# Attention sums stored unturned and scaled per tile; the second feed-forward run from the last tile to the first

### What does this kernel compute?

```python
x = x + 0.5 * ffn(layernorm(x))          # ffn: x @ W_exp + b, butterfly, gelu, butterfly, @ W_con + b
# attention on layernorm(x)
scores = jnp.where(causal, einsum('bhqd,bhkd->bhqk', Q, K) / sqrt(d_k), -inf)
attn = einsum('bhqk,bhkv->bhqv', softmax(scores), V)
x = x + einsum('bhsv,hdv->bsd', attn, WO)
x = x + 0.5 * ffn(layernorm(x))
```

### Which lines change?

ScalarE copies a tile's sums into one of three `OS` buffers, and the sync engine's queue stores the 17 rows of each of the four query blocks to DRAM (`o_parts`, head by head, unturned). Transposes of `OS` and the scaling after them are gone from attention. After the last head ends a tile, the values of all 16 heads for that tile are loaded with features on partitions, the denominators repeated over 16 partitions; VectorE takes the reciprocal of 128x1024 denominators and multiplies once per tile (`scaled`), which gives the left side of the WO projection without a transpose. The second feed-forward goes from tile 7 to tile 0. For tile 7 the WO projection (slots 18 to 21) and the transposes of the normalized rows (slot 28) are in the last head, with the reciprocal root of the variance made by VectorE alone.

```diff
+WO_AT, XT_AT = 18, 28
+O_BUFFERS = 3
-        OS = XN[:, 0, 0:P]
+        OS = [sb(f"OS{i}", [P, P]) for i in range(O_BUFFERS)]
@@ sync
+            def store_sums(h, j):
+                q = h * NT + (NT - 1 - j)
+                sp.wait_ge(os_ev, q + 1)
+                for qs in range(BT):
+                    t0 = j * TILE + qs * P
+                    sp.dma_start(o_parts[h, :, t0:t0 + P], OS[q % O_BUFFERS][qs * Q32:qs * Q32 + DV, :]
+                                 ).then_inc(os_out[q % O_BUFFERS], 16)
+            def load_sums(k):
+                ...
+                for h in range(H):
+                    rows = slice(h * DH % P, h * DH % P + DH)
+                    sp.dma_start(OT[k % 2][rows, h * DH // P, :], o_parts[h, 0:DH, ts]).then_inc(ld_o[k % 2], 16)
+                    sp.dma_start(SUMS[k % 2][rows, h * DH // P, :], o_parts[h, DH:DV, ts].to_broadcast([DH, TILE])
+                                 ).then_inc(ld_o[k % 2], 16)
@@ head_loads, once a tile of every head
+                    store_sums(h, j)
@@ scalar, take_sums
-                act.wait_ge(ot_ps, h * NT + (NT - 1 - j))
-                nc.scalar.activation(OS[:, :], O_SUM, ACT.Copy).then_inc(os_ev, 1)
+                if q >= O_BUFFERS:
+                    act.wait_ge(os_out[q % O_BUFFERS], 16 * BT * (q // O_BUFFERS))
+                nc.scalar.activation(OS[q % O_BUFFERS][:, :], O_SUM, ACT.Copy).then_inc(os_ev, 1)
@@ vector
-            def take_o(h, j):
-                ...
-                nc.vector.reciprocal(RC[:, :], O[:, :, DH]).then_inc(o_rc, 1)
-                ...
-                nc.vector.tensor_tensor(OA[:, j * BT:(j + 1) * BT, hs], O[:, :, 0:DH],
-                                        RC[:, :].unsqueeze(2).to_broadcast([P, BT, DH]), ALU.mult).then_inc(o_ev, 1)
+            def scaled(k):
+                dve.wait_ge(ld_o[k % 2], 16 * 2 * H * (k // 2 + 1))
+                ot, sums = OT[k % 2], SUMS[k % 2]
+                link(nc.vector.reciprocal(sums[:, :, :], sums[:, :, :]))
+                nc.vector.tensor_tensor(XT2B[:, :, :], ot[:, :, :], sums[:, :, :], ALU.mult).then_inc(ot_rdy, 1)
@@ tensor
-            def turn_sums(h, j):
-                ...
-                nc.tensor.transpose(bank(slot_bank("sums", q), P), OS[:, :], ident[:, :]).then_inc(ot_ps, 1)
@@ turn
-                    for d in chain(h, s):
-                        turn_sums(*d)
...
+                    if not more and WO_AT <= s < WO_AT + BT:
+                        if s == WO_AT:
+                            ...
+                            pe.wait_ge(ot_rdy, 1)
+                        y_blocks(Y_W0, (s - WO_AT,), XT2B, WO, DK)
+                    if not more and s == XT_AT:
+                        transposes(XN, xn_rdy, 2 * NT, seq_f2(0))
@@ the second feed-forward
-                    if b == 6 and ahead:
-                        transposes(XN2B, or_rdy, t + 1, seq_w(t + 1))
...
-            with pe.Fori(0, NT - 1) as t:
-                up2(t, True)
-                pe.wait_ge(xt_rdy, seq_w(t + 1) + 1)
+            for k in range(NT - 1):
+                up2(k)
+                pe.wait_ge(ot_rdy, k + 2)
                 y_blocks(...)
```

More of the change, by code:

```diff
@@ L22 @@
 f32r = mybir.dt.float32r
+i32 = mybir.dt.int32
 bf16 = mybir.dt.bfloat16
@@ L44 @@
 EPS = 1e-5
+RSQRT_BITS = 0x5F3759DF
 CH = [(j, c) for j in range(NT - 1, -1, -1) for c in range(j, -1, -1)]
@@ L125, in program @@
         MROW = [sb(f"MROW{i}", [PARTS * NB // 2, P]) for i in range(2)]
-        RC = sb("RC", [P, BT])
         PS = ctx.enter_context(nc.psum_tensor("PS", [P, 8 * 512], f32))
@@ L130, in bank, with tr_bank, y_bank @@
             return PS[:, b * 512:b * 512 + n]
-        def y_bank(b):
-            return bank(6 + b % 2, D)
+        def tr_bank(seq):
+            return 4 if seq == seq_f2(0) else 0
+        def y_bank(b, y=None):
+            return bank((4 if y == Y_W0 else 6) + b % 2, D)
         TURNS = []
@@ L155, in program, with wide @@
         g_ = G[:, :, :].rearrange("p a b -> p (a b)")
-        XN2B = vv[:, 0:BT * D].rearrange("p (b d) -> p b d", b=BT)
-        XT2B = vv[:, BT * D:2 * BT * D].rearrange("p (k t) -> p k t", k=DK)
+        def wide(i):
+            return oa[:, i * DK * TILE:(i + 1) * DK * TILE].rearrange("p (k t) -> p k t", k=DK)
+        OT, SUMS, XT2B = [wide(i) for i in range(2)], [wide(2 + i) for i in range(2)], wide(4)
         def fold_scratch(t):
@@ L174, in wc_block @@
             return WC[:, b, :]
+        o_parts = nc.dram_tensor("o_parts", [H, DV, S], f32).ap()
         scratch = {n: nc.dram_tensor(f"{n}_parts", [PARTS, H * DH, S], f32).ap() for n in "qk"}
@@ L190, in program @@
         xn_rdy, tr_ps, xt_rdy, xb_rdy = sem("xn_rdy"), sem("tr_ps"), sem("xt_rdy"), sem("xb_rdy")
-        or_rdy = sem("or_rdy")
+        ot_rdy = sem("ot_rdy")
+        os_out = [sem(f"os_out{i}") for i in range(O_BUFFERS)]
+        ld_o = [sem(f"ld_o{i}") for i in range(2)]
         h_ps, gelu_done, y_ps, y_ev = sem("h_ps"), sem("gelu_done"), sem("y_ps"), sem("y_ev")
@@ L206, in program @@
             sem(n) for n in ("vh_rdy", "mx_ps", "mx_red", "m_step", "m_rdy", "mt_ps", "mt_ev"))
-        os_ev, ot_ps = sem("os_ev"), sem("ot_ps")
-        o_rc, o_ev, out_done = sem("o_rc"), sem("o_ev"), sem("out_done")
+        os_ev, out_done = sem("os_ev"), sem("out_done")
         passed = [sem(f"passed_{e}") for e in ("pool", "dve", "pe", "sp")]
-        FREE_Y, FREE_H, FREE_QK, FREE_V, FREE_MX, FREE_O, FREE_PB = 2, 4, 4, 2, 2, 1, 2
+        FREE_Y, FREE_H, FREE_QK, FREE_V, FREE_MX, FREE_PB = 2, 4, 4, 2, 2, 2
         def seq_f(t):
@@ L222, in seq_p, with seq_f2, last_first @@
             return 2 * t + 2 if t < NT - 1 else 2 * NT - 1
[L224 to L228, removed]
+        def seq_f2(k):
+            return 2 * NT + k
+        def last_first(k):
+            return NT - 1 - k
         def y_w(t):
@@ L248, in program @@
         x_v = x.rearrange("(t b p) d -> t p b d", p=P, b=BT)
-        out_v = out.rearrange("(t b p) d -> t p b d", p=P, b=BT)
         def tile_blocks(t):
-            return bass.ds(t * BT, BT) if not isinstance(t, int) else slice(t * BT, (t + 1) * BT)
+            return slice(t * BT, (t + 1) * BT)
         def block_at(t, b):
-            return bass.ds(t * BT + b, 1) if not isinstance(t, int) else slice(t * BT + b, t * BT + b + 1)
+            return slice(t * BT + b, t * BT + b + 1)
         def inner_product(eng, F, link, loaded):
@@ L314, in tiles_ending @@
             return [j for j in range(NT) if LAST[j] == n]
-        def chain(h, s):
-            hh, n = (h, s - 2) if s >= 2 else (h - 1, s - 2 + NCH)
-            return [(hh, j) for j in tiles_ending(n)]
         def slot_items(h, more):
@@ L326, in slot_items @@
                         yield "max", (h + 1) * NMX + (s - LAG) * BT + qs
-                for hh, j in chain(h, s):
-                    yield "sums", hh * NT + (NT - 1 - j)
                 if s == TB_AT:
@@ L429, in _ @@
             load_slice(None, NQ, 1, NT - 1, ld_nxt[NT - 1])
+            def store_sums(h, j):
[6 more added lines that the diff above has]
+            def load_sums(k):
+                j = last_first(k)
+                q = (H - 1) * NT + k
+                sp.wait_ge(os_out[q % O_BUFFERS], 16 * BT * (q // O_BUFFERS + 1))
+                if k >= 2:
+                    sp.wait_ge(ot_rdy, k - 1)
+                ts = slice(j * TILE, (j + 1) * TILE)
+                for h in range(H):
[3 more added lines that the diff above has]
+                                 ).then_inc(ld_o[k % 2], 16)
             def head_loads(h, more):
@@ L448, in _ @@
             load_m(2 * H - 1, 1)
[L450 to L456, removed]
+            for j in range(NT - 1, -1, -1):
+                store_sums(H - 1, j)
+                if last_first(j) < 2:
+                    load_sums(last_first(j))
+            out_v = out.rearrange("(t b p) d -> t p b d", p=P, b=BT)
+            for k in range(NT):
+                if k + 2 < NT:
+                    load_sums(k + 2)
+                t = last_first(k)
+                sp.wait_ge(y_ev, ((y_f2(k) if k < NT - 1 else Y_LAST) + 1) * BT + FREE_Y)
+                sp.dma_start(out_v[t], X[:, tile_blocks(t), :]).then_inc(out_done, 16)
             sp.wait_ge(out_done, 16 * NT)
@@ L532, in _ @@
             head_masks(H - 1, False)
-            with pool.Fori(0, NT) as t:
-                add_bias(t, t + 2 * NT)
+            for k in range(NT):
+                add_bias(last_first(k), k + 2 * NT)
         @block.scalar
@@ L654, in _ @@
             turn(H - 1, False)
[L656 to L667, removed]
+            for k in range(NT - 1):
+                gelus(k + NT, y_f2(k) - 1)
+                std(k + NT + 3, slice(0, BT))
             gelus(2 * NT - 1, Y_LAST)
@@ L683, in _ @@
             dve.sem_inc(mx_red, FREE_MX)
-            dve.sem_inc(o_ev, FREE_O)
             nc.vector.memset(MXP[:, :, :], -3e38)
@@ L708, in _, with finish_stats @@
                 first_stats(t)
```

(114 more changed lines are left out.)

### What does the profiler show before the change?

The page is one execution under the profiler, slowest core; times in us unless marked ns, Lnnn a source line. Parts: engine busy times, 40 slices in busy tenths (PEclk is TensorE's granted clock), DMA queues, the critical chain, the costliest instruction groups (busy, mean ns, idle before and its releaser), DMA issues.

```text
span 2232.9 us, 59088 instructions
## 1 busy us (share of the span) xinstructions
PE 2123.4 (95%) x24152; PEld 1269.9 (57%) x24152; DVE 1674.1 (75%) x3831; ACT 1361.1 (61%) x1601; POOL 252.8 (11%) x723
## 2 busy tenths in 40 slices
PE   1699999889999999999999999999999999979999
PEld 0566665535555555555555555555555555558887
DVE  7734445467999999999999999999999997023332
ACT  2432222207787777877878778777787777843222
POOL 8200000000101101011010110101101101000000
PEclk8899999958999999999999999999999999989999
DMA  7012111121212112111111121111111110000000
GB/s 212 1 45 87 53 47 47 47 59 20 45 27 42 35 34 44 31 39 41 31 43 32 38 43 29 44 31 39 45 27 42 34 27 24 2 1 19 19 19 19
DMA packets 68721, 87.31 MB, mean 39 GB/s; under 512 B 20496, under 2 KB 35440, under 8 KB 68208
## 3 DMA queue, kind: packets, MB, share of 16 engines
q1 hardware_dynamic: 67760, 83.45, 14.7%
q0 software_dynamic: 704, 0.25, 0.1%
HBM read 62.15 MB, written 20.97 MB: 37 GB/s over the span
## 4 chain that ended last, share of the span: by engine, by line
PE 91%; DVE 5%; ACT 2%; issue 1%; SPq 1%; DMA 0%; ACTq 0%; DVEq 0%
PE PS L1038 30%; PE PS L1162 29%; PE PS L1020 12%; PE PS L1142 7%; PE PS L1011 6%; PE PS L1073 3%; PE PS L1172 2%; PE PS L977 1%; PE PS L1091 1%; DVE OA L747 1%; DVE MXP L818 1%; DVE BNS L699 1%; DVE OA L737 0%; ACT PG L573 0%; SPq L353 0%
## 5 line engine op out<-in xcount | busy, mean ns | idle before, releaser
L632 ACT ACTIVATE PG<-PS 128x1024 f32<-128x1024 f32 (+1 forms) x1152 | 1119.8, 978 | 282.2 <-PE PS L1142 237.1
L818 DVE TENSOR_REDUCE MXP<-PS 128x1 f32<-128x512 f32 x1792 | 1112.1, 686 | 48.7 <-PE PS L1038 46.2
L1038 PE MATMUL PS<-KT,QT 48*128 48x512 f32 (+3 forms) x2304 | 862.2, 441 | 8.3 <-DVE MXP L818 7.1
L1142 PE MATMUL PS<-QT,KT 50*128 50x512 f32 (+1 forms) x2304 | 812.5, 433 | 4.9 <-DMA QT<-MROW 2.8
L1162 PE MATMUL PS<-PG,VH 128*17 128x128 f32 x16896 | 727.9, 276 | 0.4 <-ACT XN L640 0.4
L1162 PEld LDWEIGHTS PS<-PG,VH 128*17 128x17 f32 x16896 | 400.9, 97 | 359.3 <-issue 283.7
L1038 PEld LDWEIGHTS PS<-KT,QT 48*128 48x128 f32 x2304 | 360.2, 186 | 302.1 <-DVE MXP L818 176.3
L1142 PEld LDWEIGHTS PS<-QT,KT 50*128 50x128 f32 x2304 | 340.9, 185 | 20.1 <-issue 19.6
L814 DVE CUSTOM_DVE_ANT_0 PS<-PS,MASK 128x128 f32<-128x128 f32 (+3 forms) x512 | 250.9, 504 | 87.5 <-PE PS L1038 87.2
L518 POOL TENSOR_SCALAR_AFFINE_SELECT PG<-PG 128x128 f32<-128x128 f32 x512 | 137.0, 292 | 1344.7 <-ACT PG L632 1343.9
L1020 PE MATMUL PS<-MD,PG 128*128 128x256 f32 x1024 | 245.1, 388 | 4.2 <-DVE X L785 3.4
(11 more groups left out here) (102 smaller groups left out, 967.8 us busy)
## 6 DMA issues: line engine op xcount, KB each, us to landing
KT<-k_parts SPq DMA_DIRECT2D x256, 64.0 KB
QT<-q_parts SPq DMA_DIRECT2D x256, 64.0 KB
q_parts<-OA SPq DMA_DIRECT2D x16, 512.0 KB, 2.7
k_parts<-OA SPq DMA_DIRECT2D x16, 512.0 KB, 2.7
KT<-k_parts SPq DMA_DIRECT2D x256, 32.0 KB
QT<-q_parts SPq DMA_DIRECT2D x256, 32.0 KB
X<-x SPq DMA_DIRECT2D x8, 512.0 KB, 5.7
out<-X SPq DMA_DIRECT2D x8, 512.0 KB, 2.9
```

What stands on the lines that cost most here:

```text
L632: nc.scalar.activation(PB[n % 2][half][:, :, q0:TILE], PS[:, half * 1024:half * 1024 + 1024].rearrange("p (k q) -> p k q", k=2)[:, :, q0:T ...
L818: nc.vector.tensor_reduce(dst, bank(b), AX.X, ALU.max).then_inc(mx_red, 1)
L1038: mm(bank(4 + qs % 2 if b is None else b, w), NQ[0:SC, (BT * j + qs) * P:(BT * j + qs + 1) * P].bitcast(f32r), NK[0:SC, c * TILE:c * TILE ...
L1142: last = mm(PS[:, (2 * half + k) * 512 + q0:(2 * half + k + 1) * 512], CK[0:SM, kb * P:(kb + 1) * P].bitcast(f32r), CQ[0:SM, j * TILE + q0 ...
```

### How long did it take before?

| | value |
|---|---|
| median of 3 runs | 2233.51 us (2232.2 to 2236.19) |
| profiled execution | 2234.69 us, span 2232.9 us |
| TensorE busy | 2123.4 us, 95% |
| VectorE busy | 1674.1 us, 75% |
| ScalarE busy | 1361.1 us, 61% |
| GpSimd busy | 252.8 us, 11% |
| chain that ended last | 91% TensorE, 5% VectorE, 2% ScalarE |

### What was expected?

The prediction took VectorE to pace the fifteen heads with maxima. It summed 45 us from tile ends, 13 us net from the seam and last head, and 7 us from loop passes to 65 us: 2168 us, range 2148 to 2198 us.

### What happened to the run time?

The edit saved 2.2% of the run time.

The changed kernel takes 2185.9 us (median; 2181.74 to 2188.22), the kernel before 2234.22 us in the same comparison: ratio 0.978, 95% interval 0.9766 to 0.9793. The profiled execution has a span of 2186.3 us against 2232.9 us, 46.6 us less. The prediction was 2168 us, with 65 us to be gained.

A forecast was written before the change was run, and what follows sets the result against it.

The forecast's parts named there:

- VectorE paces it: Fifteen heads with maxima: VectorE, not TensorE, sets the pace, its 24 row reductions back to back taking 2.46 us a slot.
- the 0.38 us of scaling: Tile ends in heads with maxima: VectorE's reciprocal and scaling leave, counted in full, 120 x 0.38 = 45 us gained.
- the 0.43 us that VectorE idles at a tile end: Wait for a maximum from TensorE, held up by the transpose and its PSUM bank; none of it counted as gain.
- its low side: Tile ends: if TensorE's share of the slot is as tight, only some 0.25 us each come free, 30 us.
- The seam, 22 us of serial work to leave the end: End of attention: 30 us from last scaling to the transposes, less 8 us for six up blocks.
- The price in the last head, 9 us: Last head: the projection, 3.7 us, eight transposes, 1 us, and a 4 us stall come back; 13 us net with the seam.
- TensorE's wait for the first scaled sums: Last head: the first projection may find its data late, after stores, loads, landing and scaling; 4 us given.
- Loop passes, 1.03 us each: Second feed-forward: seven loop passes lose 1.03 us of transposes each, 7 us gained.
- The reciprocal, 6.5 us of VectorE a pass: Loop passes of the second feed-forward: VectorE's large reciprocal hides under the up blocks; no cost counted.
- The strongest way to slower: Short tiles: a 5.4 us queue backlog holding up every head returns 81 us, 2249 us; slower by over 0.2%: chance 0.04.

### Why was the prediction right in direction and range, and wrong in its reasons?

**The main cause of the gain is TensorE's time, not VectorE's.** The change took 120 transposes of the sums out of the fifteen heads with maxima, and these heads became 36.1 us shorter (1392.4 to 1356.3 us), three quarters of the 46.6 us. With the transposes alone put back these heads took 1392.4 us again; with the reciprocals and multiplications alone put back they took 1356.8 us. The same was done on a kernel whose first output projection starts four slots later, so that TensorE never waits for it in the last head. There the whole kernel took 2170.8 us, 2173.1 us with the scaling put back and 2212.7 us with the transposes put back. The second gain, 23.3 us, is the serial work that left the seam between attention and the second feed-forward.

**The step that failed: "VectorE paces it".** The forecast saw VectorE's reductions end to end at 0.615 us with no idle time between them, and took the 0.38 us of scaling at each of 120 tile ends for the gain, 45 us. It also put the 0.43 us that VectorE idles at a tile end down to the transpose; the transpose went and 0.40 us of idle time stayed. Back-to-back work does not show who sets the pace: a reduction that is waited for and one that waits look alike when the two rates are alike. A test was in the trace of the kernel before. In the last head VectorE has no maxima at all, and a slot still takes 2.44 us (timeline, ScalarE, kernel before):

```profile
1908.01 2.18 ACT L632 ACTIVATE PG<-PS 128x1024 f32<-128x1024 f32 x2 [0.26 <-PE PS L1142]
1910.45 2.18 ACT L632 ACTIVATE PG<-PS 128x1024 f32<-128x1024 f32 x2 [0.26 <-PE PS L1142]
```

ScalarE waits for TensorE before each pair of exponentials. Two scores and eight value products make a half slot of 1.22 us on TensorE, with or without the matmuls for the maxima, which run beside the scores. VectorE's four reductions take 2.46 us, so close to the slot that its idle time of 0.4 us at a tile end was the only other sign. The forecast had priced the other reading, TensorE's 0.25 us at a tile end and 30 us in all, as its low side; measured were 36 to 42 us, or 0.30 to 0.35 us at each tile end. That the two engines' prices lie so near one another, 45 and 36 us, is luck, and it is why the time came out inside the range with the wrong engine in its largest term.

**The seam, 22 us of serial work to leave the end: right in size.** From the last copy of the sums to the first residual addition of the second projection 35.8 us became 12.5 us, 23.3 us less, of which 1.0 us belongs to that loop pass. Not all of it was work: before the change part of the seam ran at a granted clock of 0.50, where 16 projection matmuls took 6.69 us instead of 3.66 us, and by an estimate from such rows some 5 us were the clock's.

**The price in the last head, 9 us: half of what was measured.** The forecast counted 4.7 us of work moved in and 4 us for TensorE's wait for the first scaled sums. The head became 17.9 us longer. The wait was 5.3 us, near enough, although its parts were not as forecast: the 32 loads were issued every 0.46 us and not every 0.53 us, a slot took 2.44 us and not 2 us, and the reciprocal of 128x1024, which the forecast gave no size, took 6.55 us. What was left out is the clock. The granted clock fell to 0.50 in this wait and stayed there for some 20 us, at a price of about 10 us. With the projection four slots later there was neither wait nor fall, and the kernel took 15.1 us less, 2170.8 us.

The Trainium skill ("TensorE: Matmul & The Clock Gate", "What's actually happening") describes the clock as throttled at rest and released by activity. The fall behind an idle stretch agrees with this case's trace, where 5.3 us without work were followed by a granted clock of 0.50. The return is another matter: after the same kind of wait, 5.3 to 5.5 us long, it came after some 20 us in the changed kernel, after some 80 us with the scaling put back and after some 8.5 us with scaling and transposes put back, with TensorE working all that time. The measurement decides, and the return cannot be counted on at a fixed distance.

**Loop passes, 1.03 us each: right.** The forecast took eight transposes of 1.03 us in all out of each of seven passes of the second feed-forward. A pass went from 30.06 to 29.08 us. The reciprocal, 6.5 us of VectorE a pass, hides there as forecast.

**The strongest way to slower, a backlog in the sync engine's queue at short tiles, did not happen.** Stores were issued in groups of four in 1.3 to 1.5 us, not 2.1 us. With the stores in place and the transposes put back, the heads with maxima took 1392.4 us as before the change, and with the scaling put back as well 1395.4 us.

So 65 us were forecast and 48.3 us measured (46.6 in the traces): about 9 us too much for the heads with maxima, and about 9 us too little for the last head. The latter is the clock's 10 us and 1 us of waiting, less some 2 us that the eight transposes of sums gone from the last head gave (estimate, 8 x 0.25 to 0.3 us).

### What carries over to other kernels?

- Two engines that keep step do not show who leads. Look for a stretch where one of them has nothing to do: if the other's period stays, the idle one was not what held it. Then put each engine's work back alone and see which of them costs time.
- Work moved into an idle-looking stage must not make TensorE wait, even for a few microseconds. Price the wait, and then the slower clock behind it; starting four slots later was worth 15 us.
- When an experiment's whole time disagrees with every theory, split it at shared landmarks before believing it. Here VectorE's scaling put back alone made the kernel 28 us longer, and almost all of it lay in the last head, where nothing had been put back and the granted clock stayed at 0.50.

### What did the runs show of the hardware?

- The length of the stretch at a granted clock of 0.50 varied after waits of much the same length: about 8.5 us with scaling and transposes put back, 20 us in the changed kernel, and 80 us with the scaling alone put back, where it ended as the second feed-forward's up blocks began. Between the changed kernel and the last one it was worth some 27 us. It may vary between executions of one kernel as well: with the transposes alone put back, one execution took 2248.31 us at a mean granted clock of 0.960, with a stretch of over 80 us, and four took 2214.49 to 2218.78 us at 0.975 to 0.977. What sets the length was not found.
- A single transpose of 128x128 f32 between score matmuls and value products held TensorE for 0.25 us, where eight in a row took 1.03 us in the second feed-forward, 0.13 us each.
- VectorE's reciprocal of 128x1024 f32 in SBUF took 6.55 us, 6.4 ns an element of a partition, where a multiplication of the same shape took 1.23 us. On 128x4 it took 0.17 us, so the small one gives no hint of the rate.
